# Zero rows read from 98 partitions instead of 3, and K's rows placed by 12 copies instead of 18

## The chip, the cores and the metric

The kernel runs on one core of one Trainium2 chip. The metric is the device time of one execution in microseconds (us). The core has five engines that run their own instruction streams: TensorE (PE; its weight loads are PEld), VectorE (DVE), ScalarE (ACT), GpSimd (POOL) and SyncE (SP), which here does little but issue DMA copies, in order. The streams meet at semaphores only.

## What is computed

The reference is a block of four layers over 32 batches of 100 rows of 256 values, with a context of 1444 rows per batch:

```python
x = x + attention_0(layernorm(x), ctx)      # 16 heads of 16, float weights
x = x + ffn_0(layernorm(x))                 # 256 -> 688 -> 256, weights looked up in a table of 16
x = x + attention_1(layernorm(x), ctx)      # the same shape, rows quantised to 8 bits
x = x + moe_1(layernorm(x))                 # 12 experts of 640, the best 3 of each row
```

Each attention computes K and V from the context, the scores Q K, a softmax over 1444 places, and the sum over V. The last layer sends each row to 3 of 12 experts.

## The kernel before

The first 87% of the time are the two attentions and the first feed-forward layer, batch after batch; then comes the layer of experts on all rows. For the attention, K and Q are kept as sums of two bf16 parts. A tile `khat[l]` (128 partitions x 8 head pairs x 1536 places) has for each of two halves s, at partitions 64 s + 16 r with r = 0, 1, 2, the high, the low and again the high part of K, 16 partitions each; `qhat[l]` has the matching parts of Q, and three more rows for the row maxima. So one product of 128 rows gives exact enough scores. The parts are computed in another layout (`k_parts`, 128 partitions = 16 values x 8 head pairs), and copies from SBUF to SBUF bring them to their places: a source of 128 partitions x 512 places becomes 16 partitions x 8 x 512 places. These are the "copies of K": 6 pieces (s = 0, 1, columns c = 0, 1, 2) times 3 parts, 18 copies of 128 KB for each batch and layer, all issued by SP in `load_khat` (lines 488 to 501). The pieces come from TensorE (`chunk`, line 715), ScalarE (line 1024) and, last, VectorE (`low`, line 1403), whose semaphore `kv_lo` SP waits for, piece by piece.

The work is laid out by hand in slots of 48 steps. In slot A of batch b (`slot_a`) the main job is attention 0 of batch b: at each step g the scores of a group (line 675), their exponentials (line 1008, ScalarE), the low part of these (line 1224, POOL), and the sum over V (lines 694 and 696). The side job is attention 1 of batch b - 1: its K and V are computed, its copies of K are sent in steps 0 to 12, and from step 17 on TensorE computes its scores once in advance, for the row maxima only (`maxima`, line 742; VectorE reduces them, line 1375). The maxima are needed before the main job of the next slot. In slot B the two layers change places: main is attention 1 of batch b - 1, side is attention 0 of batch b + 1. The tables at the top of the file give the step at which each unit of the side job and of the small chains between the layers stands. TensorE runs this program in order, so a unit that has to wait holds all behind it. The first unit of the maxima (u = 0) waits for all copies into `qhat` and `khat`:

```python
if u == 0:
    te.wait_ge(qhat_ready[l], 16 * 8 * (b + 1))
    te.wait_ge(khat_ready[l], 16 * 18 * (b + 1))
```

SP's program has the same slots. In slot A it issues: `load_qhat` for the side layer (8 small copies, lines 476 to 486), the context (`load_ctx`, 1.4 MB), `load_khat`, loads and stores of rows, the two rows of maxima (`load_max`, line 508), and at the end `zero_rows` (line 511). In slot B: `load_qhat`, the next `x_q`, `keep_parts` (the context's parts, 1.5 MB, out to `c_dram`, line 466), `x2_in` (line 556), `load_khat`, `load_max`, `load_parts` (back from `c_dram`), `load_max`. So the zero copy stands just ahead of slot B's `load_qhat`.

`zero_rows` fills a part of `xd_dram`, 1/32 of it in each slot A. This is the table in DRAM into which the last layer scatters rows for the experts (line 1290); unused places must hold zeros. A part has 393 rows of 1 KB, read from the first 1 KB of a zero tile of three partitions (`zeros3`). Nobody waits for these copies before the last layer.

Of the kernel before, what the change touches and what calls it, by code (L numbers as in the profile page):

```python
# [27 lines left out]
BF16 = mybir.dt.bfloat16  # L28
# [5 lines left out]
B, S, D = 32, 100, 256  # L34
# [4 lines left out]
H, HD = 16, 16  # L39
# [7 lines left out]
TW = 256  # L47
SUBS = TW // 128
CT = (TOPK * B * S + (TW - 1) * E) // TW
ZERO_ROWS = 3 * (-(-CT * TW // (3 * B)))  # L50
SLOT_ROWS = ZERO_ROWS * B
EPS_LN, EPS_Q = 1e-5, 1e-8
MAGIC = 1.5 * 2.0 ** 23
# [68 lines left out]
def wait(eng, sem, value):  # L122

    if isinstance(value, int) and value <= 0:
        return
    eng.wait_ge(sem, value)
# [6 lines left out]
def before(layer, b):  # L133

    if not isinstance(b, int):
        return (1, b - 2) if layer == 0 else (0, b + 1)
    if layer == 0:
        return (1, b - 2) if b >= 2 else ((0, b - 1) if b == 1 else None)
    return (0, b + 1) if b < NB1 else (1, b - 1)


def count_before(layer, b, per, k):

    p = before(layer, b)
    return (0, 0) if p is None else (p[0], p[1] * per + k + 1)
# [22 lines left out]
def build(nc, a, out):  # L168
    with ExitStack() as ctx:
        def sem(name):  # L170
            return ctx.enter_context(nc.semaphore(name))

        def sems(name):
            return [sem(f"{name}_l{i}") for i in range(2)]

        program(nc, a, out, ctx, sem, sems)


def program(nc, a, out, ctx, sem, sems):
    def sb(stack, name, shape, dt):  # L180
        return stack.enter_context(nc.sbuf_tensor(name, shape, dt))
# [3 lines left out]
    xd_dram = nc.dram_tensor("xd_dram", (SLOT_ROWS, 2 * D), BF16, kind="Internal").ap()  # L185
# [10 lines left out]
    p1 = ExitStack()  # L196
    ctx_t = sb(p1, "ctx_t", [128, 2, TP], F32)
    c_parts = sb(p1, "c_parts", [128, 2, 2, TP], BF16)
    k_parts = sb(p1, "k_parts", [128, 2, 2, TP], BF16)
    khat = [sb(p1, f"khat{i}", [128, NP, TP], BF16) for i in range(2)]  # L200
# [2 lines left out]
    qhat = [sb(p1, f"qhat{i}", [128, NP, 2, S], BF16) for i in range(2)]  # L203
    q_parts = [sb(p1, f"q_parts{i}", [128, 2, 2, S], BF16) for i in range(2)]
    zeros3 = sb(p1, "zeros3", [3, NP, S], BF16)
    probs = sb(p1, "probs", [128, 4, 432], F32)
    rest = sb(p1, "rest", [128, 4, 432], BF16)
    mask_sb = sb(p1, "mask_sb", [S, TP], F32)
# [131 lines left out]
    const_ready = sem("const_ready")  # L340
# [14 lines left out]
    khat_ready = sems("khat_ready")  # L355
# [34 lines left out]
    out_sem = sem("out_sem")  # L390
# [18 lines left out]
    def group(g):  # L409
        return g // (KT // 2), 2 * (g % (KT // 2))  # L410
# [13 lines left out]
    def _(sp):  # L424
        def hold(sem, value):

            wait(sp, sem, value)
            if not isinstance(value, int):
                sp.sem_inc(tick, 1)
# [46 lines left out]
        def load_qhat(l, b):  # L476
            hold(dv["q0lo" if l == 0 else "q1lo"], b + 1)
            hold(sc_done[l], b * G)
            if isinstance(b, int) and b == 0:
                sp.wait_ge(const_ready, N_CONST)  # L480
            for s in range(2):
# [4 lines left out]
                sp.dma_start(qhat[l][p:p + 3, :, s, :], zeros3[:, :, :]).then_inc(qhat_ready[l], 16)  # L486

        def load_khat(l, b):
            for i in range(6):
                s, c = i // 3, i % 3  # L490
                hold(kv_lo[l], b * 12 + i + 1)
                if i == 0:
                    hold(sc_done[l], b * G)
                    if isinstance(b, int) and b == 0:
                        sp.wait_ge(const_ready, N_CONST)
                        if l == 1:
                            sp.wait_ge(lut_done, 1)
                for r, part in enumerate((0, 1, 0)):
                    p = 64 * s + HD * r
                    sp.dma_start(khat[l][p:p + HD, :, c * 512:c * 512 + 512],  # L500
                                 k_parts[:, s, part, c * 512:c * 512 + 512]).then_inc(khat_ready[l], 16)

        def load_max(l, b, h):
            hold(m_split[h][l], b + 1)
# [5 lines left out]

        def zero_rows(b):

            rows = xd_dram.rearrange("(b p r) d -> b p r d", b=B, p=3)[b]
            zero = zeros3[:, :, :].rearrange("p j q -> p (j q)")[:, 0:2 * D].rearrange("p (u c) -> p u c", u=1)
            sp.dma_start(rows, zero.to_broadcast([3, ZERO_ROWS // 3, 2 * D])).then_inc(out_sem, 16)

        def slot_a(b):
            side, post, prep = b - 1, b - 2, b + 1
# [25 lines left out]
        def slot_b(b):  # L544
            main, side = b - 1, b + 1
            if exists(side):
                load_qhat(0, side)
            if exists(b + 2):
                hold(dv["y0"], b + 2)
                sp.dma_start(x_q[:, :], a["x"][b + 2]).then_inc(x_q_in, 16)  # L550
            if exists(side):
                keep_parts(side)
            if exists(b - 1):
                hold(dv["x3"], b - 1)
                hold(x2_out, 16 * b)
                sp.dma_start(x2_in[:, :], x2_dram[b - 1]).then_inc(x2_in_s, 16)
            if exists(side):
                load_khat(0, side)
            if exists(main):
                load_max(1, main, 1)  # L560
            if exists(b):
                load_parts(b)
                hold(dv["x2"], b + 1)
                sp.dma_start(x2_dram[b], x2[:, :]).then_inc(x2_out, 16)
            if exists(side):
                load_max(0, side, 0)
# [75 lines left out]
    def _(te):  # L642
        te.wait_ge(const_ready, N_CONST)
        te.wait_ge(attn_weights, 16 * N_DMA)
# [14 lines left out]
        def scores(l, b, g, masked):  # L659
            j, t = group(g)  # L660
            if g >= 2:
                te.wait_ge(exp_done[l], b * G + g - 1)
            else:
                pl, v = count_before(l, b, G, G - 2 + g)
                wait(te, exp_done[pl], v)
            if g == 0:
                te.wait_ge(qhat_ready[l], 16 * 8 * (b + 1))
                te.wait_ge(khat_ready[l], 16 * 18 * (b + 1))
            if g % (G // 2) == 0:
                te.wait_ge(m_rows[g // (G // 2)][l], 16 * 2 * (b + 1))  # L670
            for n in range(2):
                o = sc_bank[g % 2][:, n * 2 * S:(n + 1) * 2 * S]
                if masked:
                    te.matmul(o, mask_sb[:, (t + n) * 128:(t + n + 1) * 128], ident2[:, :], start=True, stop=False)
                last = te.matmul(o, khat[l][:, j, (t + n) * 128:(t + n + 1) * 128],  # L675
                                 qhat[l][:, j, :, :].rearrange("p s q -> p (s q)"), start=not masked, stop=True)
            last.then_inc(sc_done[l], 1)
# [47 lines left out]
        def maxima(l, b, u, masked):  # L725
            hu, c = u // 3, u % 3
            j, s = hu // 2, hu % 2
            n = min(MC, T - c * MC)
            if u == 0:
                te.wait_ge(qhat_ready[l], 16 * 8 * (b + 1))  # L730
                te.wait_ge(khat_ready[l], 16 * 18 * (b + 1))
                if masked:
                    te.wait_ge(mask_ready, 16 * (b + 1))
            if u >= 2:
                te.wait_ge(m_red[l], b * 48 + u - 1)
            else:
                pl, v = count_before(l, b, 48, 46 + u)
                wait(te, m_red[pl], v)
            o = mx_bank[u % 2][0:S, 0:n]
            if masked:  # L740
                te.matmul(o, ident[0:S, 0:S], mask_sb[:, c * MC:c * MC + n], start=True, stop=False)
            te.matmul(o, qhat[l][:, j, s, :], khat[l][:, j, c * MC:c * MC + n],  # L742
                      start=not masked, stop=True).then_inc(m_mm[l], 1)
# [251 lines left out]
    def _(ac):  # L995
# [21 lines left out]
        def high(l, b, i):  # L1017
            ac.wait_ge(kv_mm[l], b * 12 + i + 1)
            if i < 6:
                s, c = i // 3, i % 3  # L1020
                if c == 0:
                    pl, v = count_before(l, b, 16 * 18, 16 * 18 - 1)
                    wait(ac, khat_ready[pl], v)
                nc.scalar.activation(k_parts[:, s, 0, c * 512:c * 512 + 512], kv_bank[i % 2][:, :], ACT.Identity,  # L1024
                                     bias=bk[l][:, s:s + 1]).then_inc(kv_hi[l], 1)
            else:
                t = 2 * (i - 6)
                wait(ac, pv_done[l], b * G)
                if l == 1 and isinstance(b, int) and b == 0:
                    ac.wait_ge(pool_pro, 5)  # L1030
                nc.scalar.activation(vhat[l][:, t:t + 2, :, 0:HD],  # L1031
                                     kv_bank[i % 2][:, :].rearrange("p (n h d) -> p n h d", n=2, h=H),
                                     ACT.Copy).then_inc(kv_hi[l], 1)
# [168 lines left out]
    def _(po):  # L1202
# [11 lines left out]
        po.memset(rest[:, :, 4 * S:432], 0.0).then_inc(const_ready, 1)  # L1214
        po.memset(mask_sb[:, :], 0.0).then_inc(const_ready, 1)
        po.memset(zeros3[:, :, :], 0.0).then_inc(const_ready, 1)
        po.memset(half_neg[:, :], -0.5).then_inc(const_ready, 1)
        po.wait_ge(w_split, 1)
        po.memset(khat[0][:, :, :], 1.0).then_inc(const_ready, 1)
# [558 lines left out]
GROUPS = (HT + 1) // 2  # L1778
AT_LOGITS, AT_TOP, AT_SUMS, AT_PLACES = 6, 7, 8, 9
N_DMA = 21  # L1780
N_CONST = 12
N_SMALL = 8
N_CST = 7
N_PRO = 5
# [39 lines left out]
```

## Time and profile before

| | |
|---|---|
| median of 3 runs | 5707.07 us (5700.09 to 5714.35) |
| profiled execution, its own time | 5720.73 us |
| its span, first to last instruction | 5719.0 us |
| mean granted clock of TensorE | 0.863 of full |
| PE busy | 4339.5 us (76%) |
| DVE busy | 3730.8 us (65%) |
| POOL busy | 3149.2 us (55%) |
| ACT busy | 2470.1 us (43%) |
| DMA queue of SP, share of 16 engines | 33.3% |

The profile is of one execution. An engine's idle time is put down to what released the instruction behind it; "issue" means that the profile shows no releaser. A timeline row has the start and the length in us of a run of equal instructions. SP's issue rows give the time in which SP was occupied with issuing, not the time of the transfer.

### The profile page before, as it was taken

The page shows a single profiled execution, that of the slowest core. Times are in us where ns is not written, and L with a number is a line of the kernel's source. Part 1 is how long each engine was busy: PE and PEld are TensorE (multiplying, and loading weights), DVE is VectorE, ACT ScalarE, POOL GpSimd, SP SyncE. Part 2 cuts the span into 40 slices and gives each one's busy share as a digit, 9 for nine tenths or more (in the row PEclk, how much of TensorE's full clock was granted, in tenths as well). Part 3 has the DMA queues.
Part 4 walks back from the last instruction along what each step waited for, and adds up shares of the span by engine and source line. Part 5 has one row for each costly group of instructions (what it writes and reads, how often), then busy time and mean ns, then how long its engine had stood idle before and what let it go on. Part 6 is the DMA issues. An engine that isn't in the chain of part 4 may idle for free.

```text
span 5719.0 us, 120295 instructions
## 1 busy us (share of the span) xinstructions
PE 4339.5 (76%) x46609; PEld 3170.1 (55%) x46825; DVE 3730.8 (65%) x6726; ACT 2470.1 (43%) x5046; POOL 3149.2 (55%) x3413
## 2 busy tenths in 40 slices
PE   2368888888888888888888888888887888616993
PEld 1245556666666656566666666565565556314662
DVE  6956777777776777777777777767677776451113
ACT  0334444444444444444444444444444444322330
POOL 1415556565655655565566666555565656363225
PEclk8578989898888999998899899988899998657995
DMA  3253333333333333333333333334333332332223
GB/s 79 84 126 76 76 76 76 75 76 74 73 73 70 74 72 72 75 76 76 76 76 76 76 76 76 76 72 76 76 76 73 76 76 44 66 132 97 67 67 98
DMA packets 398393, 444.65 MB, mean 78 GB/s; under 512 B 102764, under 2 KB 373956, under 8 KB 393732
## 3 DMA queue, kind: packets, MB, share of 16 engines
q1 hardware_dynamic: 387108, 398.74, 33.3%
q10 hardware_dynamic: 3520, 18.48, 1.2%
q0 software_dynamic: 7200, 19.67, 1.0%
q8 instruction: 381, 6.24, 0.5%
q14 instruction: 184, 1.51, 0.1%
HBM read 178.96 MB, written 95.72 MB: 48 GB/s over the span
## 4 chain that ended last, share of the span: by engine, by line
PE 48%; DVE 26%; issue 11%; POOL 10%; ACT 2%; DMA 2%; SPq 1%; DVEq 0%; POOLq 0%; ACTq 0%
DVE mx L1375 9%; PE bank L742 9%; PE bank L720 8%; POOL rest L1224 7%; PE bank L675 6%; PE bank L715 5%; PE bank L694 4%; PE bank L947 3%; PE bank L810 3%; DVE y L1441 3%; PE bank L696 3%; PE bank L759 2%; PE bank L962 2%; DVE k_parts L1403 2%; POOL xd_dram L1290 1%
## 5 line engine op out<-in xcount | busy, mean ns | idle before, releaser
L1224 POOL TENSOR_TENSOR rest<-probs 128x400 bf16<-128x400 f32 x3072 | 2757.4, 917 | 1951.6 <-ACT probs L1008 1947.9
L1375 DVE TENSOR_REDUCE mx<-bank 100x1 f32<-100x482 f32 (+1 forms) x3072 | 1907.1, 651 | 940.9 <-PE bank L742 928.9
L1008 ACT ACTIVATE probs<-bank 128x400 f32<-128x400 f32 x3072 | 1516.8, 503 | 2091.6 <-PE bank L675 2050.7
L742 PE MATMUL bank<-khat,qhat 128*100 128x482 bf16 (+1 forms) x3072 | 1214.0, 421 | 817.9 <-DVE mx L1375 403.0
L694 PE MATMUL bank<-v_mem,probs 128*128 128x33 bf16 (+1 forms) x12288 | 1207.3, 183 | 69.1 <-POOL rest L1224 62.5
L696 PE MATMUL bank<-v_mem,rest 128*128 128x33 bf16 (+1 forms) x12288 | 1177.2, 179 | 0.0
L675 PE MATMUL bank<-qhat,khat 128*128 128x200 bf16 x6144 | 1126.4, 268 | 29.4 <-DMA qhat<-m_parts 19.7
L694 PEld LDWEIGHTS bank<-v_mem,probs 128*128 128x128 bf16 (+1 forms) x12288 | 971.1, 99 | 249.2 <-POOL rest L1224 126.8
L742 PEld LDWEIGHTS bank<-khat,qhat 128*100 128x100 bf16 x3072 | 362.0, 128 | 997.1 <-DVE mx L1375 564.1
L696 PEld LDWEIGHTS bank<-v_mem,rest 128*128 128x128 bf16 (+1 forms) x12288 | 875.6, 100 | 64.4 <-issue 0.5
L675 PEld LDWEIGHTS bank<-qhat,khat 128*128 128x128 bf16 x6144 | 586.2, 107 | 308.6 <-issue 74.2
L720 PE MATMUL bank<-wv,c_parts 128*128 128x256 bf16 x4608 | 701.1, 294 | 1.6 <-DVE v_mem L1407 1.4
L715 PE MATMUL bank<-c_parts,wk 128*128 128x512 bf16 x2088 | 589.3, 383 | 37.9 <-DVE c_parts L1413 11.3
L720 PEld LDWEIGHTS bank<-wv,c_parts 128*128 128x128 bf16 x4608 | 487.3, 108 | 115.4 <-issue 20.1
L1403 DVE SCALAR_TENSOR_TENSOR k_parts<-bank,bk,k_parts 128x512 bf16<-128x512 f32 x384 | 285.1, 743 | 135.3 <-ACT k_parts L1024 135.3
L1031 ACT ACTIVATE v_mem<-bank 128x512 bf16<-128x512 f32 x384 | 239.2, 623 | 155.5 <-PE bank L720 146.0
L715 PEld LDWEIGHTS bank<-c_parts,wk 128*128 128x128 bf16 x2304 | 216.9, 100 | 155.8 <-DVE k_parts L1403 15.0
L1024 ACT ACTIVATE k_parts<-bank,bk 128x512 bf16<-128x512 f32 x384 | 263.8, 687 | 81.5 <-PE bank L715 30.1
L1407 DVE TENSOR_TENSOR v_mem<-bank,v_mem 128x512 bf16<-128x512 f32 x384 | 262.7, 684 | 54.9 <-ACT v_mem L1031 54.8
L1295 POOL TENSOR_TENSOR arena<-arena 128x1280 bf16<-128x1280 f32 x49 | 113.7, 2320 | 289.3 <-ACT arena L1186 289.3
L1744 DVE TENSOR_TENSOR acc<-bank,arena 128x256 f32<-128x256 f32 x98 | 41.6, 424 | 307.5 <-ACT arena L1176 307.5
L1186 ACT ACTIVATE arena<-bank,b1a 128x256 f32<-128x256 f32 x245 | 104.3, 471 | 214.8 <-PE bank L947 213.7
(245 smaller groups left out, 4103.9 us busy)
## 6 DMA issues: line engine op xcount, KB each, us to landing
khat<-k_parts SPq DMA_DIRECT2D x1152, 128.0 KB, 6.4
c_dram<-c_parts SPq DMA_DIRECT2D x32, 1536.0 KB, 6.3
c_parts<-c_dram SPq DMA_DIRECT2D x96, 512.0 KB, 4.2
ctx_t<-in_ctxT SPq DMA_DIRECT2D x32, 1444.0 KB, 6.2
v_mem<-in_mask ACTq DMA_DIRECT2D x32, 564.1 KB
arena<-in_w SPq DMA_DIRECT2D x24, 640.0 KB, 5.5
xd_dram<-zeros SPq DMA_DIRECT2D x32, 393.0 KB
acc<-xd_dram SPq DMA_DIRECT2D x49, 256.0 KB, 2.8
```

Of the source, the lines that this page charges most:

```text
L675: last = te.matmul(o, khat[l][:, j, (t + n) * 128:(t + n + 1) * 128], qhat[l][:, j, :, :].rearrange("p s q -> p (s q)"), start=not masked, ...
L694: te.matmul(o, pb[0:r, 2 * c + 1:2 * c + 256:2], v, start=(t + n == 0 and s == 0), stop=False, skip_group_check=True)
L696: last = te.matmul(o, rest[0:r, g % 4, c:c + 128], v, start=False, stop=(t + n == KT - 1), skip_group_check=True)
L715: last = te.matmul(kv_bank[i % 2][:, :], wk[l][:, pw, k, s * 128:s * 128 + 128], c_parts[:, pc, k, c * 512:c * 512 + 512], start=(n == 0), ...
L720: last = te.matmul(kv_bank[i % 2][:, half * D:(half + 1) * D], c_parts[:, pc, k, t * 128:t * 128 + 128], wv[l][:, pw, k, :], start=(n == 0 ...
L742: te.matmul(o, qhat[l][:, j, s, :], khat[l][:, j, c * MC:c * MC + n], start=not masked, stop=True).then_inc(m_mm[l], 1)
L1008: nc.scalar.activation(probs[:, g % 4, 0:4 * S], sc_bank[g % 2][:, 0:4 * S], ACT.Exp).then_inc(exp_done[l], 1)
L1024: nc.scalar.activation(k_parts[:, s, 0, c * 512:c * 512 + 512], kv_bank[i % 2][:, :], ACT.Identity, bias=bk[l][:, s:s + 1]).then_inc(kv_hi ...
L1224: po.tensor_tensor(rest[:, g % 4, 0:4 * S], probs[:, g % 4, 0:4 * S], hi, ALU.subtract).then_inc(res_done[l], 1)
L1375: ve.tensor_reduce(mx3[:, h, s * 4 + jj, c:c + 1], mx_bank[u % 2][0:S, 0:min(MC, T - c * MC)], AX.X, ALU.max).then_inc(m_red[l], 1)
L1403: ve.scalar_tensor_tensor(k_parts[:, s, 1, c * 512:c * 512 + 512], kv_bank[i % 2][:, :], bk[l][:, s:s + 1], k_parts[:, s, 0, c * 512:c * 5 ...
L1407: ve.tensor_tensor(vhat[l][:, t:t + 2, :, HD:2 * HD], kv_bank[i % 2][:, :].rearrange("p (n h d) -> p n h d", n=2, h=H), vhat[l][:, t:t + 2 ...
```

## The change

The zero copy reads 98 partitions of a new tile `zero_row` and writes four rows of 1 KB from each (392 rows a part in place of 393, so the table has 12544 rows in place of 12576; 12544 are used). `load_khat` sends columns 0 and 1 of a half together, after the second of the two pieces, and column 2 alone: 12 copies, 6 of 256 KB with rows of 2 KB and 6 of 128 KB. All counts of `khat_ready` follow. One memset on POOL at the start is new.

```diff
-ZERO_ROWS = 3 * (-(-CT * TW // (3 * B)))
+ZERO_ROWS = CT * TW // B
...
+    zero_row = sb(p1, "zero_row", [ZERO_ROWS // 4, 2 * D], BF16)
...
         def load_khat(l, b):
-            for i in range(6):
-                s, c = i // 3, i % 3
+
+            for i, w in ((1, 2), (2, 1), (4, 2), (5, 1)):
+                s, c = i // 3, i % 3 - w + 1
                 hold(kv_lo[l], b * 12 + i + 1)
-                if i == 0:
+                if i == 1:
                     hold(sc_done[l], b * G)
...
                 for r, part in enumerate((0, 1, 0)):
                     p = 64 * s + HD * r
-                    sp.dma_start(khat[l][p:p + HD, :, c * 512:c * 512 + 512],
-                                 k_parts[:, s, part, c * 512:c * 512 + 512]).then_inc(khat_ready[l], 16)
+                    sp.dma_start(khat[l][p:p + HD, :, c * 512:(c + w) * 512],
+                                 k_parts[:, s, part, c * 512:(c + w) * 512]).then_inc(khat_ready[l], 16)
...
         def zero_rows(b):
-            rows = xd_dram.rearrange("(b p r) d -> b p r d", b=B, p=3)[b]
-            zero = zeros3[:, :, :].rearrange("p j q -> p (j q)")[:, 0:2 * D].rearrange("p (u c) -> p u c", u=1)
-            sp.dma_start(rows, zero.to_broadcast([3, ZERO_ROWS // 3, 2 * D])).then_inc(out_sem, 16)
+            rows = xd_dram.rearrange("(b p r) d -> b p r d", b=B, r=4)[b]
+            zero = zero_row[:, :].rearrange("p (u c) -> p u c", u=1)
+            sp.dma_start(rows, zero.to_broadcast([ZERO_ROWS // 4, 4, 2 * D])).then_inc(out_sem, 16)
...
-                te.wait_ge(khat_ready[l], 16 * 18 * (b + 1))
+                te.wait_ge(khat_ready[l], 16 * 12 * (b + 1))
...
-                    pl, v = count_before(l, b, 16 * 18, 16 * 18 - 1)
+                    pl, v = count_before(l, b, 16 * 12, 16 * 12 - 1)
...
+        po.memset(zero_row[:, :], 0.0).then_inc(const_ready, 1)
...
-N_CONST = 12
+N_CONST = 13
```

## Rows read from the trace of the kernel before

**Rows 1.** The page's chain that ended last, its shares by engine.
```profile
PE 48%; DVE 26%; issue 11%; POOL 10%; ACT 2%; DMA 2%; SPq 1%; DVEq 0%; POOLq 0%; ACTq 0%
```

**Rows 2.** Waits of TensorE, whole span: us in total, times, longest us.
```profile
PE bank L742 <- DVE mx L1375: 403.0, 536, 6.7
PE bank L742 <- issue: 398.5, 62, 13.7
```

**Rows 3.** Waits of TensorE in three stretches: 320 to 340, 1991.7 to 2136.2, 4880 to 4905.
```profile
PE bank L742 <- issue: 9.6, 1, 9.6
...
PE bank L742 <- issue: 12.9, 2, 10.6
...
PE bank L742 <- issue: 13.7, 1, 13.7
```

**Rows 4.** Timeline of TensorE, first maximum of slot A and of slot B.
```profile
2020.36 0.61 PE L742 MATMUL bank<-khat,qhat 128*100 128x482 bf16 x1 [2.32 <-issue]
...
2092.49 1.01 PE L742 MATMUL bank<-khat,qhat 128*100 128x482 bf16 x2 [10.61 <-issue]
```

**Rows 5.** Timeline of SP's issues from the zero copy to the copies of K, slot B.
```profile
2052.17 0.72 SPq L515 DMA_DIRECT2D xd_dram<-zeros  x1
2052.99 11.92 SPq L484 DMA_DIRECT2D qhat<-q_parts  x3
...
2071.34 0.44 SPq L550 DMA_DIRECT2D x_q<-in_x  x1
...
2072.69 14.27 SPq L500 DMA_DIRECT2D khat<-k_parts  x18
```

**Rows 6.** The same timeline, K's copies of slot A, and the next slot A's `qhat`.
```profile
1998.66 16.29 SPq L500 DMA_DIRECT2D khat<-k_parts  x18
...
2135.40 1.91 SPq L484 DMA_DIRECT2D qhat<-q_parts  x3
...
2140.87 0.69 SPq L460 DMA_DIRECT2D ctx_t<-in_ctxT  x1
```

**Rows 7.** Timeline of VectorE, K's second and last piece in slot B.
```profile
2059.24 0.75 DVE L1403 SCALAR_TENSOR_TENSOR k_parts<-bank,bk,k_parts 128x512 bf16<-128x512 f32 x1 [0.87 <-ACT k_parts L1024]
...
2069.88 0.75 DVE L1403 SCALAR_TENSOR_TENSOR k_parts<-bank,bk,k_parts 128x512 bf16<-128x512 f32 x1 [1.30 <-ACT k_parts L1024]
```

**Rows 8.** DMA: 2054 to 2062; 2006 to 2018, 40 slices; window 2074 to 2076 (as rows 11).
```profile
DMA packets 309, 0.22 MB, mean 27 GB/s; under 512 B 117, under 2 KB 309, under 8 KB 309
q1 hardware_dynamic: 309, 0.22, 18.0%
...
GB/s 133 157 147 181 167 157 123 113 113 113 130 157 147 161 174 157 174 164 161 178 161 171 178 140 116 116 102 133 147 147 150 178 161 126 113 113 106 137 164 126
q1 hardware_dynamic: 1890, 1.72, 112.0%
...
2074.00:2076.00 2.00, 1.87 (x20) 1.53 (x21) 1.97 (x6) 0.50 (x1) 1.57 (x3) 1.00 1.09 436
```

**Rows 9.** Timeline of POOL at the start, with its idle time.
```profile
28.94 10.34 POOL L1219 MEMSET khat<- 128x12288 bf16 x1 [20.83 <-DVE wv L1331]
```

**Rows 10.** K's copies, issue to landing: B's first, B's last and A's first, A's last.
```profile
DMA to landing us min/median/max: 6.5/6.5/6.5
...
DMA to landing us min/median/max: 6.0/6.0/6.0
...
DMA to landing us min/median/max: 5.9/5.9/5.9
```

**Rows 11.** Windows: us, PE, PEld, DVE, ACT, POOL busy (instructions), PEclk, DMA share, GB/s.
```profile
2081.88:2092.49 10.61, 0.00 (x1) 0.03 (x1) 0.58 (x1) 0.34 (x1) 0.91 (x2) 0.65 0.96 144
...
2092.49:2095.30 2.81, 2.81 (x12) 1.88 (x13) 1.33 (x3) 0.15 (x1) 0.00 (x0) 0.50 0.00 0
2236.23:2242.10 5.87, 5.87 (x40) 4.10 (x40) 2.58 (x6) 1.63 (x3) 1.18 (x2) 0.50 0.12 15
```

**Rows 12.** The zero copies: SP's issue ns min/median/max, first and last start.
```profile
L515 SPq DMA_DIRECT2D xd_dram<-zeros x32: 712/717/727, 447.4 to 4926.2; - x32
```

More of the change, by code:

```diff
@@ L730, in maxima @@
                 te.wait_ge(qhat_ready[l], 16 * 8 * (b + 1))
-                te.wait_ge(khat_ready[l], 16 * 18 * (b + 1))
+                te.wait_ge(khat_ready[l], 16 * 12 * (b + 1))
                 if masked:
```

## The prediction

> **What bounds the kernel now.** I read the chain of waits first. TensorE (PE) holds about half of it and VectorE a quarter [rows 1], so the kernel runs at the pace of TensorE's in-order program, and what matters is where TensorE stands still. The waits of TensorE over the span name two large groups, both in front of the row maxima of the scores, line 742 [rows 2]. One is a wait for VectorE's reduction, in 536 short pieces. The other is 398.5 us in only 62 pieces, put down to "issue": no engine released it. Its place explains it: the first maximum of a layer's batch (u = 0) waits for `qhat_ready` and `khat_ready`, the landings of the copies. So the 62 waits are one per slot, for the last copy of K.
>
> One pair of slots shows both sizes [rows 3]: 12.9 us in 2 waits, one of 10.6 in slot B (2092.49) and one of 2.3 in slot A (2020.36) [rows 4]. Without the first and the last of the 62 (9.6 and 13.7 us, in the start and the tail) 375.2 us are left over 30 pairs, 12.5 us a pair [rows 2, 3]; I split this as 10.5 for slot B and 2.0 for slot A.
>
> Why B is so long stands in the list of SP's issues. Behind the zero-row copy (2052.17) the eight small copies into `qhat` take from 2052.99 to 2071.34, 18.35 us [rows 5]. The same eight, in the slot with no zero copy ahead, take from 2135.40 to 2140.87, 5.47 us [rows 6]. SP is held 12.9 us. The first copy of K goes out at 2072.69 [rows 5], though VectorE had K's second piece ready at 2059.99 and its last at 2070.63 [rows 7]. While SP is held, the DMA engines move 27 GB/s at 18% of the sixteen, or 2.9 engines [rows 8]: a copy with three source partitions runs on three engines, and the small copies, which need these three too, are stuck behind it. Its 402 KB take about 15 us at that rate.
>
> The Trainium skill, "DMA: Bandwidth & Descriptors", section "Why a DMA increments its semaphore by 16 and not by 1", has a rule for this: a copy uses the largest number of engines up to 16 that divides the slowest dimension of both sides. By it 3 partitions give 3 engines, with which the 2.9 agrees, and 98 give 14.
>
> **Part 1, the zero rows.** Thirty-two copies of 131 x 3 rows become 32 of 98 x 4, of the same 1 KB rows. The bytes and the number of issues stay; one POOL memset is added ahead of POOL's 20.8 us of idle time at the start [rows 9], so it costs nothing (at most the 0.8 us of its like if that cover were gone, once). If the rows spread over most engines, each gets some 28 in place of 131. Bounds for what SP is still held: 0, and 12.9 us (nothing gained). I take under 0.5, since the K copies also put 8 rows on each engine and SP issues 18 of these in 14.27 us [rows 5].
>
> Slot B then goes like this. SP starts the `qhat` copies at 2052.99 and is through at 2058.5. The three issues between these and K (`x_q`, the 1.5 MB of `c_dram`, `x2_in`) take 1.35 us as now (2071.34 to 2072.69) [rows 5], to 2059.8. K's first pair is ready at 2060.0. The first copy lands 6.5 us after its issue, as now behind the same 1.5 MB [rows 10], at 2066.5. The last of the 18 now goes out at 2086.36 (the end of the row, 2086.96, less one issue of 0.60) and lands 6.0 later, at 2092.4 [rows 5, 10], so the other 17 need 13.2 us, 0.78 us each, and TensorE starts 0.1 us later. At that rate the last landing would be at 2079.7. VectorE's last piece (2070.63) plus three issues and a landing of 3 to 6 us gives 2075.5 to 2078.5, which is earlier. TensorE arrives at 2092.49 - 10.61 = 2081.88 [rows 4], 2.2 us after the last landing. In other pairs the cover will be thinner, so I leave 0.3 us of wait on average: 10.2 us saved, bounds 8.5 (a wait like slot A's stays) and 10.5.
>
> What is late next: nothing close. In the 10.61 us of the wait VectorE works 0.58, ScalarE 0.34, POOL 0.91 us [rows 11]. They have nothing left to catch up, so what follows moves forward as a whole. SP reaches its later jobs (the maxima's rows, `c_parts`) earlier or waits for TensorE as now.
>
> The clock adds to it. In the wait the granted clock falls and is 0.50 for some time after it, with TensorE busy all through: 2.81 us in one slot, 5.87 in the next [rows 11], 4.4 in the middle. Without a wait that work takes half: 2.2 us saved if TensorE alone sets the pace there, 0 if VectorE does; it is busy 1.33 of the 2.81 us, nearly half, and would be nearly full at twice the pace. I take 2.0.
>
> Part 1 in sum: 30 slots B x (10.2 + 2.0) = 366 us. The two waits at the start and in the tail have no zero copy just ahead (the first zero copy is at 447.4) [rows 12], and I count nothing for them.
>
> **Part 2, K in 12 copies.** Per slot SP issues 12 in place of 18, 6 x 0.64 us (three take 1.91 [rows 6]) = 3.8 us less of SP, and half the copies have rows of 2 KB. Pieces 0 and 3 now wait for pieces 1 and 4. In slot A the issue is not what ends last: 18 copies go out from 1998.66, the first lands after 6.0 us, the last 5.9 us after its issue at 2014.35 [rows 6, 10], and between 2006 and 2018 SP's queue fills the sixteen engines (112%) at about 145 GB/s [rows 8]. The wait is set by the rate at which the queue drains (17 copies in 15.6 us, 0.92 each). Waiting for the pairs costs nothing while several copies are still queued. So the price is that of the rate. From above: `c_dram`'s rows of 12 KB ran at 436 GB/s [rows 8]. At that rate slot A's wait goes almost: the last piece's copies go out until 2014.95 and have 3.1 us to land before TensorE is there at 2018.04 [rows 4], so I count 1.6 of the 2.0 as saved at best. From below: the lowest slices, 102 to 113 GB/s [rows 8], would add 5 to 7 us. I take the present rate, no change, because each copy still writes 16 partitions, whatever the length of its rows, and the zero copy shows (27 GB/s out of three) that few partitions can set a rate by themselves.
>
> **Sum.** 366 + 0. The profiled execution took 5720.7 us around a span of 5719.0; minus 366 is 5354.7. It lay 13.7 above the median of 5707.1, so I forecast 5341 for the median.
>
> **Rivals.** A measurement of this kernel tells about 0.3% (17 us) from no change.
>
> (a) K's copies drain faster, and slot A's wait goes too: 30 x (1.6 + 0.3 of clock) = 57 us more, 5284. For: fewer rows and completions for the same bytes. Against: the 16 partitions. Chance 0.12.
>
> (b) They drain somewhat slower (0.1 us more per 128 KB, 1.8 a slot). Slot A pays it, 30 x 1.8, slot B's cover of 2.2 us takes most, and half a microsecond of clock comes back in each slot A: about 5341 + 70 = 5411. The same time results if VectorE's waits grow by 2 us a slot B. For: larger copies overlap less with the next one, which goes to other partitions. Chance 0.10.
>
> (c) They drain one copy at a time at 109 GB/s. Then 18 x 131 KB take 21.6 us: which is 5.1 us over the 18 x 0.92 of slot A and 7.6 over the 18 x 0.78 of slot B. Slot A waits 5.1 us more; in slot B the last landing moves from 2079.7 to 2087.3, a wait of 5.4, 5.1 less than now. The time stays at about 5707. Against: the slices lie at 102 to 181 GB/s, most of them above 109 [rows 8]. Chance 0.02. This is the rule of the Trainium skill, "SBUF — State Buffer", section "Door 1: The DMA port swizzle", by which 16 partitions reach 4 of 16 ports and some 109 GB/s; the trace shows more, so more than one copy must be in flight at a time.
>
> (d) The other side, slower: the same mechanism with a rate under 109 GB/s, the point from which it decides. At 100 GB/s the copies take 23.6 us, slot A waits 7.1 more and slot B only 3.1 less: 30 x 4.0 = 120, or 5827. No slice shown is that slow. Chance 0.02.
>
> (e) Part 1 doesn't do what it says: the 98-partition copy still lies on few engines, or the write side sets its 15 us, and SP is held as before. Then slot B keeps its wait, since it is set by the draining queue, and the time stays within 17 us of 5707. Against: rows of the same 1 KB go at 145 GB/s where 16 engines carry them [rows 8]. Chance 0.04.
>
> My forecast has 0.70: 5290 to 5400, by the bounds of part 1 (8.5 to 10.5 and 0 to 2.2 per slot B) and half a microsecond either way in slot A. The range takes in (a) and (b): 5275 to 5425. Faster 0.92, same 0.06, slower 0.02.
>
> **What would show it.** Right: the eight `qhat` issues behind the zero copy take 5 to 6 us; the first K issue of slot B stands 6 to 7 us after the slot's start in place of 19; the "issue" waits of line 742 fall from 398 to about 95 us, slot A's stay near 2 us; no stretch at 0.50 follows in the middle of slot B; slot B is 12 us shorter. Wrong: `qhat` issues still of 3 to 5 us (e); slot A's waits over 4 us (b, c, d) or under 1 (a); slot B's wait gone but its length not, with longer waits for VectorE in front of line 742.

## The result and the profile after

The changed kernel takes 5424.57 us (median of 4 runs, 5416.8 to 5433.12) against 5703.58 for the kernel before in the same comparisons (4 runs, 5687.59 to 5714.35): ratio 0.951, 95% interval 0.949 to 0.954. That is 279 us less, where 366 were forecast. The profiled execution has a span of 5431.4 us.

First the waits of TensorE over the whole span; the maxima stand on line 744 now. The row for VectorE answers to the first of [rows 2] and is nearly the same (403.0 us before); the "issue" row was 398.5 us in 62 pieces.

```profile
PE bank L744 <- DVE mx L1378: 399.1, 528, 6.7
...
PE bank L744 <- issue: 128.2, 46, 14.0
```

Then SP's issues from the zero copy to K's copies, a slot B that begins at 1943.36 (as [rows 5]), and K's copies of the slot A that follows, which begins at 2016.34:

```profile
1942.51 0.89 SPq L517 DMA_DIRECT2D xd_dram<-zero_row  x1
1943.51 2.07 SPq L485 DMA_DIRECT2D qhat<-q_parts  x3
1945.62 0.80 SPq L487 DMA_DIRECT2D qhat<-zeros  x1
1946.46 1.86 SPq L485 DMA_DIRECT2D qhat<-q_parts  x3
1948.36 0.77 SPq L487 DMA_DIRECT2D qhat<-zeros  x1
1949.17 0.44 SPq L552 DMA_DIRECT2D x_q<-in_x  x1
...
1950.54 11.96 SPq L502 DMA_DIRECT2D khat<-k_parts  x12
...
2023.93 15.82 SPq L502 DMA_DIRECT2D khat<-k_parts  x12
```

The eight `qhat` copies take 5.7 us (1943.51 to 1949.17) where they took 18.35, and K's first copy goes out 7.2 us into slot B, not 19.3. So the zero copy no longer holds SP.

The waits of TensorE in this pair of slots (1943.36 to 2079.8):

```profile
PE bank L744 <- DVE mx L1378: 9.8, 15, 2.3
PE bank L744 <- issue: 3.5, 1, 3.5
```

The first maximum of both slots in the timeline of TensorE, as [rows 4]:

```profile
1973.20 0.59 PE L744 MATMUL bank<-khat,qhat 128*100 128x482 bf16 x2
...
2046.39 0.58 PE L744 MATMUL bank<-khat,qhat 128*100 128x482 bf16 x2 [3.54 <-issue]
```

Slot B's wait is gone: its row has no idle time in brackets. But slot A's is 3.54 us, where [rows 4] had 2.32, and the windows show what goes with it (columns as in [rows 11]):

```profile
2042.00:2046.35 4.35, 0.84 (x14) 0.68 (x12) 1.44 (x4) 1.13 (x2) 1.51 (x2) 1.00 0.75 97
2046.40:2053.00 6.60, 6.60 (x69) 4.83 (x70) 4.13 (x9) 3.00 (x6) 2.68 (x3) 0.74 0.07 19
```

Right behind the wait the mean granted clock of 6.6 us is 0.74; TensorE is busy all through and half of that stretch runs at the lower level.

To compare many slots I took from each trace the mean over 27 slots of each kind (the first and last few left out): the slot's length from its first scores to the next slot's, the landing of the last copy of K counted from the slot's start, TensorE's wait for it, and the time in the slot at a granted clock of 0.50, all in us.

| kernel | A: length | landing | wait | at 0.50 | B: length | landing | wait | at 0.50 | ratio to before (95%) |
|---|---|---|---|---|---|---|---|---|---|
| before | 60.9 | 28.2 | 1.9 | 4.0 | 84.6 | 40.0 | 10.5 | 25.3 | 1 |
| changed | 63.2 | 29.5 | 3.1 | 7.0 | 72.6 | 29.5 | 0.3 | 14.4 | 0.951 (0.949 to 0.954) |
| e1 part 1 alone | 60.0 | 27.5 | 1.3 | 3.6 | 71.8 | 27.7 | 0.0 | 12.1 | 0.934 (0.930 to 0.938) |
| e2 part 2 alone | 62.7 | 29.3 | 3.0 | 5.7 | 86.5 | 41.8 | 12.0 | 28.1 | 1.022 (1.018 to 1.026) |
| e3 pairs held, 18 copies | 61.5 | 28.5 | 2.2 | 4.5 | 71.9 | 27.8 | 0.0 | 12.9 | 0.938 (0.934 to 0.941) |
| e4 zero rows from 0, 4, 8 | 60.1 | 27.7 | 1.4 | 3.2 | 72.6 | 29.9 | 0.5 | 12.9 | 0.937 (0.933 to 0.941) |
| e9 one pair of two | 61.8 | 28.7 | 2.4 | 4.6 | 71.8 | 28.5 | 0.2 | 12.0 | 0.938 (0.934 to 0.943) |
| e5 e1, context later | 59.3 | 27.2 | 0.9 | 1.7 | 72.0 | 27.9 | 0.1 | 12.1 | 0.925 (0.921 to 0.929) |
| e6 changed, context later | 62.3 | 28.8 | 2.6 | 4.9 | 71.9 | 29.5 | 0.8 | 11.1 | 0.943 (0.939 to 0.947) |
| e11 e1, halves in turn | 59.1 | 26.9 | 0.6 | 1.9 | 71.7 | 25.2 | 0.0 | 11.5 | 0.921 (0.917 to 0.924) |
| e10 e5, halves in turn | 58.6 | 26.6 | 0.4 | 0.8 | 71.4 | 24.9 | 0.0 | 10.5 | 0.920 (0.916 to 0.923) |

Each row is one execution. Its time can lie off the median of that kernel's runs, by 23 us below (e1) to 26 us above (e11), which is up to 0.9 us for a pair of slots. And slot A has the same copies of K in the kernel before, in e4 and in e1, and its last landing is at 28.2, 27.7 and 27.5. So a difference of under 1 us in one row says little by itself.

The books of the changed kernel close nearly: 30 pairs x (12.0 less in B - 2.3 more in A) = 291 us; the slots at the start take 6 more; that makes 285 of the 288 by which the spans differ.

### The profile page after: what moved, and what is told of

Read it like the earlier page. It is cut to its first block, busy times and chain, and to the rows that moved or that the text cites. A ratio compares the mean times of both kernels' runs of the same rounds, so it can differ in the third digit from the quotient of the medians.

```text
span 5431.4 us, 120128 instructions
## 1 busy us (share of the span) xinstructions
PE 4341.2 (80%) x46825; PEld 3165.4 (58%) x46825; DVE 3727.0 (69%) x6726; ACT 2474.7 (46%) x5046; POOL 3146.5 (58%) x3414
## 4 chain that ended last, share of the span: by engine, by line
PE 51%; DVE 27%; POOL 10%; issue 6%; DMA 3%; ACT 3%; SPq 1%; DVEq 0%; POOLq 0%; ACTq 0%
PE bank L744 9%; DVE mx L1378 9%; PE bank L722 8%; POOL rest L1227 7%; PE bank L677 7%; PE bank L717 5%; PE bank L696 5%; PE bank L949 3%; PE bank L812 3%; DVE y L1444 3%; PE bank L698 3%; PE bank L761 3%; PE bank L964 2%; DVE k_parts L1406 2%; POOL xd_dram L1293 2%
## 5 line engine op out<-in xcount | busy, mean ns | idle before, releaser
L744 PE MATMUL bank<-khat,qhat 128*100 128x482 bf16 (+1 forms) x3072 | 1212.9, 420 | 545.3 <-DVE mx L1378 399.1
L677 PEld LDWEIGHTS bank<-qhat,khat 128*128 128x128 bf16 x6144 | 586.7, 107 | 309.1 <-issue 72.6
L722 PE MATMUL bank<-wv,c_parts 128*128 128x256 bf16 x4608 | 683.0, 289 | 1.6 <-DVE v_mem L1410 1.3
L717 PE MATMUL bank<-c_parts,wk 128*128 128x512 bf16 x2304 | 628.8, 384 | 21.2 <-DVE k_parts L1406 10.6
L722 PEld LDWEIGHTS bank<-wv,c_parts 128*128 128x128 bf16 x4608 | 478.6, 106 | 104.6 <-issue 11.5
```

Source lines behind the costliest of these rows:

```text
L717: last = te.matmul(kv_bank[i % 2][:, :], wk[l][:, pw, k, s * 128:s * 128 + 128], c_parts[:, pc, k, c * 512:c * 512 + 512], start=(n == 0), ...
L722: last = te.matmul(kv_bank[i % 2][:, half * D:(half + 1) * D], c_parts[:, pc, k, t * 128:t * 128 + 128], wv[l][:, pw, k, :], start=(n == 0 ...
```

## The experiments

**Which part costs.** e1 and e2 make one part of the change each.

e1_zero_only, against the kernel before:

```diff
-ZERO_ROWS = 3 * (-(-CT * TW // (3 * B)))
+ZERO_ROWS = CT * TW // B
...
+            zero = zero_row[:, :].rearrange("p (u c) -> p u c", u=1)
+            sp.dma_start(rows, zero.to_broadcast([ZERO_ROWS // 4, 4, 2 * D])).then_inc(out_sem, 16)
```

> Part 1 alone (zero rows from 98 partitions), K's copies left at 18. Theory P (the missing 80 us are the price of part 2, grouping K's copies: slot A's last landing 1.3 us later, its wait 1.2 us longer, and more time at the half clock): slot B's wait goes as in the changed kernel (first K issue 6 to 7 us into the slot, wait under 0.5), slot A stays as before (last landing 28.2 us into the slot, wait 1.9, length 60.9). Time 5340 to 5360, ratio to the kernel before 0.935 to 0.940. Theory Q (they are the price of part 1: with slot B's pause gone, slot A's copies or clock suffer): slot A is 2.3 us longer here too, 5425 or so, ratio 0.950.

5328.86 us, ratio 0.934. Theory P holds. Part 1 alone saves 6.6%, more than the whole change. Slot A is not longer than before (60.0 and 60.9 us, a difference that two single executions don't resolve). The waits of a pair of slots of e1 (1898.29 to 2028.14) have 0.6 us where the changed kernel has 3.5 and the kernel before 12.9:

```profile
PE bank L743 <- DVE mx L1377: 10.1, 16, 2.3
...
PE bank L743 <- issue: 0.6, 1, 0.6
```

e2_k_only, against the kernel before:

```diff
-            for i in range(6):
-                s, c = i // 3, i % 3
+            for i, w in ((1, 2), (2, 1), (4, 2), (5, 1)):
+                s, c = i // 3, i % 3 - w + 1
...
+                    sp.dma_start(khat[l][p:p + HD, :, c * 512:(c + w) * 512],
+                                 k_parts[:, s, part, c * 512:(c + w) * 512]).then_inc(khat_ready[l], 16)
```

> Part 2 alone (K in 12 copies), the zero rows from 3 partitions as before. SP is held 12.9 us as before, so slot B's wait stays near 10.5. Theory P: slot A's last landing moves from 28.2 to 29.4 us into the slot, slot A is about 2.3 us longer, slot B's end of the queue is later by up to 0.5: 5775 to 5800, ratio 1.012 to 1.017. Theory Q: slot A is as before, no slower than 5707.

5836.86 us, ratio 1.022: worse than even theory P said. Slot A is as in the changed kernel; slot B, where nothing covers the queue, waits 1.5 us longer and spends 2.8 us more at the half clock. Part 2 is a loss in both orders: 2.2% alone, 0.951 - 0.934 = 1.7% on top of part 1, which is 98 us of 5704.

**Waiting or size.** e3_pairs_held has the changed kernel's order of waits but sends each pair as twice three 128 KB copies:

```diff
-                for r, part in enumerate((0, 1, 0)):
-                    p = 64 * s + HD * r
-                    sp.dma_start(khat[l][p:p + HD, :, c * 512:(c + w) * 512],
+                for cc in range(c, c + w):
+                    for r, part in enumerate((0, 1, 0)):
+                        p = 64 * s + HD * r
+                        sp.dma_start(khat[l][p:p + HD, :, cc * 512:cc * 512 + 512],
```

> The changed kernel, but each pair is sent as 128 KB copies (18 a layer) issued together after the second of the two pieces. If waiting for the second piece is what makes slot A's last landing later (first issue 7.6 in place of 6.9 us into the slot, pieces 0 and 3 held back), the time is that of the changed kernel, 5425, and the last landing 29.4. If the size of the copies is (a 256 KB copy keeps its 16 partitions busy for longer, and the next one overlaps less), the last landing is near 28.2 and the time 5340 to 5370.

5356.88 us, ratio 0.938. So size is what costs most, as the expectation's second case had it. From e1 to e3 (waiting) slot A's last landing moves from 27.5 to 28.5, from e3 to the changed kernel (size) from 28.5 to 29.5; in slot B waiting moves it by 0.1 us and size by 1.7. In the ratios size is 0.938 to 0.951, resolved, or 78 us of 5704. Waiting is 0.934 to 0.938, with intervals that overlap; with the spread of slot A's landing (28.2 to 27.5 for the same copies) even its sign is not shown. The first copy of slot B shows what the size does to one copy, in the time from issue to landing behind the same 1.5 MB, here in e3 (128 KB):

```profile
DMA to landing us min/median/max: 6.6/6.6/6.6
```

and here in the changed kernel (256 KB):

```profile
DMA to landing us min/median/max: 8.3/8.3/8.3
```

In e3 the second copy, with which as much has arrived as with the first of 256 KB, lands 0.94 us after the first (median over the slots), so before the larger one.

e9_half_grouped groups only the first half:

```diff
-            for i, w in ((1, 2), (2, 1), (4, 2), (5, 1)):
+            for i, w in ((1, 2), (2, 1), (3, 1), (4, 1), (5, 1)):
```

> The changed kernel with the pair of the first half (pieces 0 and 1) sent in 256 KB copies, the second half in copies of 128 KB: 15 copies. If the loss of the 256 KB copies lies in their size as such, each pair costs about half of it: slot A's last landing between 27.5 and 29.5, near 28.4, time halfway, 5375 to 5395, ratio about 0.943. If it is only the pair late in the queue (pieces 3 and 4, held back until 17 us) that counts, the time is that of e1_zero_only, 0.934 to 0.937.

5349.32 us, ratio 0.938. Neither case of the expectation came out as it stands. Slot A's last landing is 28.7, a little over halfway; the time is less than halfway, within e3's interval, and its own interval overlaps e1's. So the first pair moves the landing, and what it costs in time is not resolved; the second costs time (0.938 to 0.951) though it moves the landing less. What goes with it: from e9 to the changed kernel slot A's wait grows by 0.7 us (2.4 to 3.1) and the time at 0.50 by 2.4 (4.6 to 7.0); from e1 to e9 the wait grew by 1.1 us and the time at 0.50 by 1.0. Here the last part of the wait was the dearer one by the clock.

**What limits the zero copy.** e4_zero_3_apart is the kernel before, with three source partitions again, but others:

```diff
-            zero = zeros3[:, :, :].rearrange("p j q -> p (j q)")[:, 0:2 * D].rearrange("p (u c) -> p u c", u=1)
+            zero = zero_row[0:9:4, :].rearrange("p (u c) -> p u c", u=1)
```

> Kernel before, but the three source partitions of the zero copy are 0, 4 and 8 of a 12-partition tile in place of 0, 1 and 2. The same 3 x 131 rows of 1 KB, K's copies left at 18. If what limits the copy is that three engines have 131 rows each, at 110 ns a row, nothing changes: SP held 12.9 us, 5707. If neighbouring partitions share one way into the memory (3 x 1 KB per 110 ns is 27 GB/s in sum), a row takes some 50 ns, the copy 7 us in place of 15, SP is held some 4 us, and K's first copy goes out 10 to 11 us into slot B; slot B's last landing is then near 31.5, its wait about 2 us: 5400 to 5450.

5347.41 us, ratio 0.937: nearly all of part 1's gain, with the same 3 x 131 rows. The second theory holds, and the gain is larger than it said. SP's issues behind the zero copy of a slot B at 1773.5:

```profile
1773.12 3.91 SPq L485 DMA_DIRECT2D qhat<-q_parts  x3
1777.07 1.11 SPq L487 DMA_DIRECT2D qhat<-zeros  x1
1778.23 2.78 SPq L485 DMA_DIRECT2D qhat<-q_parts  x3
...
1781.85 0.44 SPq L551 DMA_DIRECT2D x_q<-in_x  x1
```

The DMA view of the first 6 us of that slot:

```profile
DMA packets 830, 0.50 MB, mean 83 GB/s; under 512 B 436, under 2 KB 829, under 8 KB 829
```

The eight issues take 8.7 us (5.5 undisturbed, 18.35 before), at 83 GB/s in place of the 27 of [rows 8]. So three source partitions with 131 rows each are a delay of some 3 us even when they lie apart; the other 10 came from their being neighbours, with 27 GB/s for all three.

**What limits K's copies.** e7 and e8 are e1 without one of K's three parts, so two thirds of K's bytes; the scores lack that part. They differ in the partitions written, and in one thing more: the second copy of each piece reads the high part again in e7 and the low part in e8, from the same 128 partitions.

e7_same_side writes partitions 0 to 15 and 32 to 47 of each half:

```diff
-                for r, part in enumerate((0, 1, 0)):
+                for r, part in ((0, 0), (2, 0)):
```

e8_two_sides writes 0 to 15 and 16 to 31:

```diff
-                for r, part in enumerate((0, 1, 0)):
+                for r, part in ((0, 0), (1, 1)):
```

> Part 1 alone, but of K's three parts the second (the low part, partitions 16 to 31 of a half) is not sent: 12 copies of 128 KB, all into partitions 0 to 15 and 32 to 47 of a half. If the partitions written set the queue's rate, and 32 to 47 share their way into the memory with 0 to 15, copies land one behind the other at 109 GB/s, 1.2 us each, in the backed-up part of slot B. If the rate belongs to the DMA engines as such, they land 0.8 to 0.9 us apart as before, or at the issue's 0.64.

> As e7_same_side, but the third part (the repeated high part, partitions 32 to 47 of a half) is left out and the second sent: 12 copies of 128 KB, alternately into partitions 0 to 15 and 16 to 31. The same bytes, issues and sources as e7. If the partitions written set the rate, two copies overlap and land 0.6 to 0.7 us apart, at the rate of issue; if the rate belongs to the engines, as in e7.

5237.15 and 5220.03 us, one run each. In the backed-up part of slot B the copies land 1.2 us apart in e7 and 0.6 to 0.8 us in e8 (medians over the slots; in e7 0.8 to 1.0 where the first half gives way to the second). That the source makes this difference is unlikely: in e7 a copy lands 1.2 us behind the one before both where the two read the same places and where they read different pieces. The last lands 26.9 us into slot B in e7, 21.9 in e8. The DMA view of e7 from 1758 to 1766:

```profile
DMA packets 974, 0.90 MB, mean 112 GB/s; under 512 B 112, under 2 KB 973, under 8 KB 973
...
q1 hardware_dynamic: 973, 0.88, 106.7%
```

and of e8 from 1739 to 1745:

```profile
DMA packets 1232, 1.14 MB, mean 189 GB/s; under 512 B 139, under 2 KB 1231, under 8 KB 1231
...
q1 hardware_dynamic: 1231, 1.12, 107.1%
```

Both queues count as full; the rate is 112 GB/s where all copies write the one set of partitions and 189 where neighbouring copies alternate. All three parts in their order (0 to 15, 16 to 31, 32 to 47) lie between, 155 GB/s in e1 from 1784 to 1796:

```profile
DMA packets 2035, 1.87 MB, mean 155 GB/s; under 512 B 229, under 2 KB 2034, under 8 KB 2034
```

The 112 GB/s of e7 (a copy of 131 KB each 1.2 us is 109) are near what the Trainium skill, "SBUF — State Buffer", section "Door 1: The DMA port swizzle", gives for 16 partitions (about 109), and by its map partitions 0 to 15 and 32 to 47 share their ports, and 16 to 31 have others; e7 and e8 agree with that.

**Versions that use it.** In slot A the queue starts behind the 1.4 MB of the next context. e5_zero_ctx issues that load near the end of slot B:

```diff
 def slot_a(b):
-            if exists(prep):
-                load_ctx(prep)
...
 def slot_b(b):
+            if exists(b + 2):
+                load_ctx(b + 2)
             if exists(side):
                 load_max(0, side, 0)
```

> Part 1 alone (as in e1_zero_only), and the load of the next context (1.4 MB) issued near the end of slot B in place of ahead of K's copies in slot A. In e1 slot A's first copy of K is issued 6.8 us into the slot and lands only at 12.6, behind the context; 17 more follow at 0.9 each. Theory P (slot A's wait is set by the queue that drains): the first lands by 10, the last at 26 to 26.5 (three issues after the last piece, 21.4, and a landing), slot A's wait falls from 1.3 to under 0.3 us and its time at half clock with it: 1.2 to 2 us a slot A, 5270 to 5300, ratio 0.922 to 0.928. Rival: the pieces' own times set it (last piece 21.4 us into the slot), and nothing changes: 0.934.

5274.71 us, ratio 0.925, as expected in time, though not in place: the first copy lands 9.6 us into slot A in place of 12.8, the last only 0.3 us earlier, at 27.2, since the copies drain more slowly now (1.03 us each, 0.88 in e1). Why is open: the shorter queue may be the reason, and no run shows it. The gain is 0.3 us of wait and 1.9 us less at 0.50.

e6_after_ctx makes the same move in the changed kernel (12 copies):

> The changed kernel (12 copies, pairs of 256 KB), with the context's load moved as in e5. If the 256 KB copies cost only because the queue is backed up behind the context, the move takes it away: slot A's wait under 1, ratio near 0.925 as in e5. If they cost by themselves (a pair occupies the same partitions for twice as long, pieces 3 and 4 go only at 17 us), slot A's last landing is still some 1.5 to 2 us later than in e5, near 29, and the ratio 0.940 to 0.945.

5370.00 us, ratio 0.943, and a last landing in slot A of 28.8, as the second case had it. The 12 copies cost 1.8% against e5 too, so their loss does not come from the backlog behind the context.

e11_alt and e10_alt_ctx compute and send K's pieces with the two halves in turn, e11 from e1 and e10 from e5, in all four places where a piece's half and column are named (one of them shown):

```diff
-                s, c = i // 3, i % 3
+                s, c = i % 2, i // 2
```

> As e1_zero_only, with the two halves in turn as in e10. In e1 the queue in slot A drains at 0.87 us a copy from 12.6 to 27.5. With the halves in turn it should drain at 0.65 to 0.8 and so be limited by the last piece: last landing 26.3 to 26.8, wait 0.3 in place of 1.3, 5280 to 5300, ratio 0.926 to 0.930. If the order of halves does not matter, 0.934.

> As e5_zero_ctx, and K's pieces are computed and sent with the two halves in turn (s = i mod 2, c = i div 2 in place of s = i div 3, c = i mod 3). The second half's partitions start at 64. Theory: copies into partitions 0 to 47 and into 64 to 111 do not share their way into the memory, so neighbouring pieces overlap and the queue drains at 0.65 to 0.8 us a copy in place of 1.05; slot A's last landing moves from 27.2 to about 26.3, its wait from 0.9 to under 0.3, and 0.5 us of low clock goes: 5230 to 5260, ratio 0.917 to 0.922. Rival: the rate at the end is set by the last piece's three copies alone (last issue 22.9, landing 27.2), and the time stays at 0.925.

5241.27 us (0.921) and 5235.32 us (0.920); the two are not told apart. e11 is faster than it was expected to be (0.926 to 0.930). In e11, from 1764 to 1774 in a slot B, K's queue runs at 197 GB/s, with all 18 copies sent:

```profile
DMA packets 2147, 1.97 MB, mean 197 GB/s; under 512 B 240, under 2 KB 2146, under 8 KB 2146
```

Copies land 0.65 us apart in slot B, at SP's rate of issue. In slot A they land 0.75 us apart until the last piece, and the wait is 0.6 us. The move of the context adds little on top.

e10 came out at the expected time, but not by the expected way. Its text has slot A's copies land 0.65 to 0.8 us apart in place of 1.05; they land 1.00 us apart, as in e5 (1.03), halves in turn or not. The DMA view of a slot A of e5 from 2107 to 2116 (11 to 20 us into the slot):

```profile
DMA packets 1374, 1.26 MB, mean 140 GB/s; under 512 B 153, under 2 KB 1373, under 8 KB 1373
...
q1 hardware_dynamic: 1373, 1.25, 101.1%
```

and of one of e10 from 2093 to 2102:

```profile
DMA packets 1428, 1.31 MB, mean 145 GB/s; under 512 B 159, under 2 KB 1427, under 8 KB 1427
...
q1 hardware_dynamic: 1427, 1.30, 96.9%
```

So the partitions written are not the only thing that sets this queue's rate; what holds it at 1.0 us a copy there is open. These versions beat both kernels: 8% less than before, 3% less than the change.

## Why the prediction was right or wrong

**What bounds the kernel: right.** The 62 waits were for K's copies, and SP was held by the zero copy. The clock follows the waits as forecast: behind slot B's wait the lower level is gone, 14.4 us at 0.50 in the slot in place of 25.3. What is left lies at about 24 to 32 and 60 to 76 us into the slot (means over the slots); the kernel before has such stretches too, ahead of its wait and at 72 to 84 us.

**Part 1: right in place and size.** Forecast 366 us; e1 measured a ratio of 0.934 (0.930 to 0.938), 376 us of 5704. Slot B is 12.0 us shorter in the changed kernel (12.2 forecast), 12.8 in e1. SP is through with `qhat` in 5.7 us (5.5). Two things were off. The last landing in slot B is at 27.7 us in e1 where 26.3 was forecast (2079.7 less the start at 2053.4), so the cover is thinner. Most of that is the rate: the text took 13.2 us for 17 copies from one slot, and the mean of 27 slots is 14.0 in the kernel before and 14.1 in e1. It cost nothing, since TensorE still came later; so the size came out right with a cover that was booked too thick. And the reason given for SP's delay, that three engines carry all rows, was only the smaller part of it: e4 shows that with three partitions that lie apart 10 of the 13 us go. The 27 GB/s that the text read as a property of few partitions was the better clue.

**Part 2: wrong, and this is the step that failed.** The text says: "Waiting for the pairs costs nothing while several copies are still queued" and "I take the present rate, no change". It booked 0 us; the runs show 98 us lost on top of part 1, 78 of them with the size of the copies (e3 to the changed kernel). Its own argument, that 16 partitions are written whatever the row's length, only rules out a gain. That is what it was used for, and it left the loss at 0. The second sentence is the one that the runs refute; the cost of waiting is not resolved (0.934 to 0.938). Both rest on one picture: a queue that drains at a fixed rate. The runs show a rate that depends on what stands in the queue: in slot B 112 GB/s when all copies write the one set of partitions, 189 to 197 when neighbours alternate. Longer stretches on the same 16 partitions (size) leave less to overlap; size moved the last landing by 1.0 us in slot A and 1.7 in slot B. That this is how size acts is argued from e7, e8 and e11, not shown by itself: row length and copy size were not separated, and e10's slot A shows that something else can set the rate as well.

The second part of the error is the price of a microsecond. Slot A's last landing moved by 1.3 us against the kernel before and its wait by 1.2, but the slot by 2.3, and with it went the time at 0.50, from 4.0 to 7.0 us. The signs named ahead show it too: the "issue" waits fell to 128 us and not to 95, and slot A's wait is 3.1 us and not near 2.

**The rivals.** Rival (b), with a chance of 0.10, is closest to what happened: 5411 with 0.1 us more per 128 KB and slot A's wait up by 1.8 us. Measured are 5424.6, 1.8 to 2.0 us over the 18 times 128 KB (e1 to the changed kernel, 0.1 each), and a wait up by 1.2 against the kernel before, 1.8 against e1. Its reason, that larger copies overlap less, fits; VectorE's waits did not grow (403.0 to 399.1 us). Rival (a) is refuted by e1 to e3. Rivals (c) and (d), one copy at a time, are what e7 provokes, but not what K's order does. Rival (e) did not occur.

## What to carry to other kernels

When a DMA's row says "few partitions", ask which partitions, not only how many: here three source partitions with the same rows gave 27 or 83 GB/s in all (the small copies beside them counted in). The rate of a queue of copies can depend on which copies stand next to each other, so before merging copies to save issues, look whether issue is what ends last (here it wasn't), and try reordering them so that neighbours write different partitions; that gained 1.4% here (e1 to e11) where merging lost 1.7%. It did not do so everywhere: with the context moved (e5 to e10) the gain is within the noise. And price a wait of TensorE with the clock behind it.

## What the runs showed of the hardware

Behind the zero copy with its three source partitions the issuing engine was held. In the kernel before, SP spent 5.26 us in one issue of a 25 KB copy (its timeline, below), 0.6 otherwise; behind the copy with 98 source partitions the eight issues took 5.7 us in all.

```profile
2052.99 5.26 SPq L484 DMA_DIRECT2D qhat<-q_parts  x1
```

Three neighbouring source partitions gave 27 GB/s in all, three that are 4 apart 83, both with the small copies beside them. In the backed-up queue of slot B copies of 128 KB into 16 partitions ran at 112 GB/s where all went to 0 to 15 and 32 to 47 of a half (e7), at 189 where every other went to 16 to 31 (e8), and at 197 with all three parts and the halves at 0 and at 64 in turn (e11), against 155 half by half (e1); the profile calls the queue full in each case.
